# Attention scores from two fp32r parts, with the heads of a pair on the two row halves of TensorE

**Trace summary.** How to read it: one execution, slowest core, us unless ns; L and a number is a source line. 1 busy time by engine, 2 the same in 40 slices (tenths; PEclk the granted TensorE clock), 3 DMA queues, 4 the chain that set the end, 5 groups by cost and what they waited for, 6 DMA issues and landing times. The chain is left out here.

```text
span 4517.8 us, 91024 instructions
## 1 busy us (share of the span) xinstructions
PE 3761.6 (83%) x30396; PEld 2187.4 (48%) x30396; DVE 2956.7 (65%) x5304; ACT 2129.2 (47%) x3073; POOL 572.0 (13%) x368
## 2 busy tenths in 40 slices
PE   7289999999999999999993669959969996499990
PEld 4134443443444344344441348838744543389990
DVE  6288888888888888888872634452345556347773
ACT  7046666666666666666650222222222232236662
POOL 0411111111111111111110000000000000233335
PEclk9589999999999999999996679989989997699995
DMA  6301111111111111111115010000000000326663
GB/s 221 119 25 28 31 37 28 35 37 28 32 30 37 26 37 37 29 31 31 37 27 159 10 63 28 19 19 1 0 21 0 0 0 0 135 97 225 233 212 119
DMA packets 188618, 257.77 MB, mean 57 GB/s; under 512 B 72169, under 2 KB 147785, under 8 KB 182409
## 3 DMA queue, kind: packets, MB, share of 16 engines
q1 hardware_dynamic: 170781, 173.84, 13.6%
q0 software_dynamic: 17376, 78.13, 5.0%
HBM read 196.40 MB, written 68.29 MB: 59 GB/s over the span
## 5 line engine op out<-in xcount | busy, mean ns | idle before, releaser
L799 DVE TENSOR_TENSOR att_kmax<-att_kmax,again 128x512 f32<-128x512 f32 x1980 | 1322.4, 683 | 172.6 <-PE again L485 157.6
L682 ACT ACTIVATE att_prob<-score 128x1024 f32<-128x1024 f32 x1024 | 1041.2, 1021 | 564.9 <-DVE score L831 397.4
L485 PE MATMUL again<-att_q,att_k 96*128 96x512 bf16 (+3 forms) x2508 | 840.5, 362 | 127.3 <-DVE att_kmax L799 72.9
L572 PE MATMUL oacc<-att_prob,att_v 128*32 128x256 f32 (+1 forms) x8704 | 662.1, 381 | 0.0
L485 PE MATMUL score<-att_q,att_k 128*128 128x512 bf16 (+3 forms) x2434 | 626.7, 352 | 25.6 <-issue 25.0
L485 PEld LDWEIGHTS again<-att_q,att_k 96*128 96x128 bf16 x2508 | 214.7, 97 | 772.5 <-DVE att_kmax L799 567.4
L572 PEld LDWEIGHTS oacc<-att_prob,att_v 128*32 128x32 f32 x8704 | 216.3, 109 | 333.8 <-issue 295.9
L736 POOL PARTITION_ALL_REDUCE att_allmax<-att_kmax x66 | 213.4, 3234 | 1224.6 <-DVE att_kmax L799 1218.7
L781 DVE TENSOR_TENSOR again<-again,att_band 128x147 f32<-128x147 f32 (+2 forms) x726 | 258.7, 356 | 136.8 <-PE again L485 134.6
L485 PEld LDWEIGHTS score<-att_q,att_k 128*128 128x128 bf16 x2434 | 225.8, 101 | 151.0 <-issue 31.2
L491 PE MATMUL item_acc<-att_qband,att_ktab 96*128 96x32 bf16 x2822 | 195.0, 236 | 84.5 <-DMA att_qband<-q_parts 77.6
(11 more groups left out here) (262 smaller groups left out, 6594.5 us busy)
## 6 DMA issues: line engine op xcount, KB each, us to landing
att_qband<-q_parts SPq DMA_DIRECT2D x216, 64.0 KB, 2.1
att_q<-q_parts SPq DMA_DIRECT2D x216, 64.0 KB, 2.2
att_k<-k_late SPq DMA_DIRECT2D x216, 64.0 KB, 2.2
att_k<-k_early SPq DMA_DIRECT2D x216, 64.0 KB, 2.2
slots<-in_blank SPq DMA_DIRECT2D x1, 9984.0 KB, 33.5
moe_xg<-slots SPq DMA_DIRECT2D x39, 256.0 KB, 2.9
results<-moe_y SPq DMA_DIRECT2D x39, 256.0 KB, 2.2
ffn_wb<-router_rows SPq DMA_DIRECT2D x64, 128.0 KB, 3.3
```

The lines of the kernel that those rows point to most:

```text
L485: mm = nc.tensor.matmul(out[:, c - a:d - a], k[early][u][0:rows, kt * P:(kt + 1) * P], q[u][0:rows, c:d], start=True, stop=True)
L572: mm = nc.tensor.matmul(oacc[g * VC:(g + 1) * VC, a - g * QG:b - g * QG], v[u % 2][:, early, kt * VC:(kt + 1) * VC], prob[f % NPROB][:, a: ...
L682: nc.scalar.activation(prob[f % NPROB][:], score[f % 2][:], ACT.Exp, scale=0.25).then_inc(exp_done, 1)
L799: nc.vector.tensor_tensor(here, here, again[c][:], ALU.max).then_inc(again_read, 1)
```

**Timings so far.**

| what | value |
|---|---|
| time, median of 3 runs | 4518.95 us (4518.93 to 4521.84) |
| profiled execution, its time / its span | 4519.64 us / 4517.8 us |
| TensorE / VectorE / ScalarE busy | 83% / 65% / 47% |
| attention products `again` (PE, L485) | from 205.2 to 2363.8 us, 2508 matmuls, 840.5 us busy |
| attention products `score` (PE, L485) | 2434 matmuls, 626.7 us busy |
| value products (PE, L572) | 8704 matmuls, 662.1 us busy |
| maxima (DVE, L799) | 1980, mean 683 ns, 1322.4 us busy |
| band adds to `again` (DVE, L781) / to `score` (DVE, L831) | 726, 356 ns / 577, 397 ns |
| exponentials (ACT, L682) | 1024, mean 1021 ns |
| 1000 to 2000 us, the middle of attention | PE 932.52, DVE 845.01, ACT 639.97 us busy, granted clock 0.98 |

**Computes.**

```python
attn1 = jnp.einsum('bhqd,bhkd->bhqk', q, k)
attn2 = jnp.einsum('bhqd,qkd->bhqk', q, rel_k[clip(k - q, -20, 20) + 20])
attn = softmax((attn1 + attn2) / 4, axis=-1)
w1 = jnp.einsum('bhqk,bhkd->bhqd', attn, v)
w2 = jnp.einsum('bhqk,qkd->bhqd', attn, rv2)   # rv2: rel_v, placed as rel_k is
out = (w1 + w2).transpose(0, 2, 1, 3).reshape(B, S, E) @ Wo.T + bo
```

**Change tried.** Projections now write keys and queries as two fp32 parts, a high one rounded to fp32r and the remainder (the three bf16 parts of the queries stay for the band). The stacked operands have three products, 48 rows, plus the two guard rows. Heads u and u+1 share one tile: the even head lies on partitions 0 to 49, the odd one on 64 to 113. The two matmuls of the next step's scores are no longer issued together: each is issued next to one of the following head's chunks, which lies on the other row half. The value products stand between the two pairs. The ones under the key guard rows are set before the stacks are loaded. VectorE's program in the attention loop is not touched.

```diff
+        pair = [sb(f"pair{i}", [P, 2, CH], F32R) for i in range(4)]
...
+                        nc.scalar.activation(pair[n % 4][:, 0, :], acc[a][:], ACT.Identity,
+                                             bias=bias_of(key)).then_inc(high_rdy, 1)
...
+                        nc.vector.tensor_tensor(pair[n % 4][:, 1, :], full[n % 2][:], pair[n % 4][:, 0, :].bitcast(F32),
+                                                ALU.subtract).then_inc(low_rdy, 1)
...
+PAIR_ROWS = 3 * HD
+QX_ROWS, KX_ROWS = (0, 1, 0), (0, 0, 1)
+GUARD = PAIR_ROWS
+SIDE = P // 2
...
-        q = [sb(f"q{u}", [P, S], BF16) for u in range(HEADS)]
-        k = [[sb(f"k{l}{u}", [P, S], BF16) for u in range(HEADS)] for l in range(2)]
+        q = [sb(f"q{i}", [P, S], F32R) for i in range(HEADS // 2)]
+        k = [[sb(f"k{l}{i}", [P, S], F32R) for i in range(HEADS // 2)] for l in range(2)]
...
+        def rows_of(stack, u, rows):
+
+            base = SIDE * (u % 2)
+            return stack[u // 2][base + rows.start:base + rows.stop, :]
...
-                    scores_of(score[f % 2], half * HALF, (half + 1) * HALF, u, kt, P).then_inc(score_rdy, 1)
...
-                    def maximum_chunk(f, c):
+                    def score_and_maximum(f, c):
+
 
                         u, half, kt = plan[f][:3]
                         nxt = (u + 1) % HEADS
...
+                        if c == 0:
+                            score_free(f + 1, j)
 
                         pe.wait_ge(again_read, j * 2 * NS + NC + 2 * f + c - 1 + ONE)
                         a = half * HALF + c * CH
-                        scores_of(again[c], a, a + CH, nxt, kt, KS).then_inc(again_rdy, 1)
+                        su, shalf, skt = plan[(f + 1) % NS][:3]
+                        sa = shalf * HALF
+                        mine, other = segments(sa + c * CH, sa + (c + 1) * CH, CH, skt), segments(a, a + CH, CH, kt)
+                        for i in range(max(len(mine), len(other))):
+                            if i < len(mine):
+                                mm = product(score[(f + 1) % 2], sa, mine[i], su, skt, GUARDED)
+                                if c == 1 and i == len(mine) - 1:
+                                    mm.then_inc(score_rdy, 1)
+                            if i < len(other):
+                                mm = product(again[c], a, other[i], nxt, kt, PLAIN)
+                                if i == len(other) - 1:
+                                    mm.then_inc(again_rdy, 1)
...
                     for f, st in enumerate(plan):
-                        scores(f + 1, j)
-                        maximum_chunk(f, 0)
+                        score_and_maximum(f, 0)
                         if f:
                             value_products(f - 1)
-                        maximum_chunk(f, 1)
+                        score_and_maximum(f, 1)
...
```

More of the change, by code:

```diff
@@ L63, in project_qkv @@
 def project_qkv(nc, t, scratch):
-    qs, kh, kl, vs = scratch
+    qs, qx, kh, kl, vs = scratch
     with ExitStack() as ctx:
@@ L85, in project_qkv @@
         f_rdy, p1_rdy, r_rdy, p2_rdy, p3_rdy = (sem(n) for n in ("f_rdy", "p1_rdy", "r_rdy", "p2_rdy", "p3_rdy"))
+        high_rdy, low_rdy = sem("high"), sem("low")
+        pair_out = [sem(f"pair_out{i}") for i in range(4)]
         v_rdy = sem("v_rdy")
@@ L88, in project_qkv @@
         v_out, pad_out = sem("v_out"), sem("pad_out")
-        units = [(0, ("q", 0), qs, 0), (1, ("q", 1), qs, 1), (2, (0, 0), kh, 0), (2, (0, 1), kl, 0),
+        units = [(0, ("q", 0), qx, 0), (1, ("q", 1), qx, 1), (2, (0, 0), kh, 0), (2, (0, 1), kl, 0),
                  (3, (1, 0), kh, 1), (3, (1, 1), kl, 1)]
@@ L93, in project_qkv @@
         NUB = NU * CPB
+        NQ = 2
+        NQB = NQ * CPB
         def bias_of(key):
             return cols[:, key[1], 0:1] if key[0] == "q" else kbias[:, key[0], key[1]:key[1] + 1]
-        def s_slot(c, s):
-            return (c * NU + s) % 4
         sem.start()
@@ L119, in _ @@
                         for s, (_, _, dst, e) in enumerate(units):
[L121 to L124, removed]
+                            u = c * NU + s
+                            here = bass.ds(b * E + e * P, P), slice(c * CH, (c + 1) * CH)
+                            sp.wait_ge(low_rdy, b * NUB + u + 1 + ONE)
+                            sp.dma_start(dst.rearrange("a r n -> r a n")[here[0], :, here[1]],
+                                         pair[u % 4][:].bitcast(F32)).then_inc(pair_out[u % 4], 16)
+                        for e in range(NQ):
+                            m = c * NQ + e
+                            sp.wait_ge(p3_rdy, b * NQB + m + 1 + ONE)
+                            sp.dma_start(qs.rearrange("a r n -> r a n")[bass.ds(b * E + e * P, P), :, c * CH:(c + 1) * CH],
+                                         part[m % 4][:]).then_inc(part_out[m % 4], 16)
                     sp.wait_ge(v_rdy, b * CPB + CPB + ONE)
@@ L129, in _ @@
                 for i in range(4):
-                    sp.wait_ge(part_out[i], 16 * B * NUB // 4 + ONE)
+                    sp.wait_ge(part_out[i], 16 * B * NQB // 4 + ONE)
+                    sp.wait_ge(pair_out[i], 16 * B * NUB // 4 + ONE)
                 sp.wait_ge(v_out, 16 * B + ONE)
-                for dst in (qs, kh, kl):
+                for dst in (qs, qx, kh, kl):
                     sp.dma_start(dst[:, NH * HD:NHP * HD], dst[:, 0:4 * HD]).then_inc(pad_out, 16)
                 sp.dma_start(vs[NH:NHP], vs[0:4]).then_inc(pad_out, 16)
-                sp.wait_ge(pad_out, 64 + ONE)
+                sp.wait_ge(pad_out, 80 + ONE)
             @block.tensor
@@ L147, in _ @@
                             unread = [u[0] for u in units][::-1].index(a) if c else 0
-                            pe.wait_ge(p1_rdy, b * NUB + c * NU - unread + ONE)
+                            pe.wait_ge(high_rdy, b * NUB + c * NU - unread + ONE)
                             for k in range(EK2):
@@ L166, in first_part @@
                         act.wait_ge(qk_mm, b * 4 * CPB + 4 * (n // NU) + a + 1 + ONE)
-                        act.wait_ge(r_rdy, b * NUB + max(n - 1, 0) + ONE)
+                        act.wait_ge(low_rdy, b * NUB + max(n - 1, 0) + ONE)
                         nc.scalar.activation(full[n % 2][:], acc[a][:], ACT.Identity,
                                              bias=bias_of(key)).then_inc(f_rdy, 1)
-                        act.wait_ge(part_out[n % 4], b * (16 * NUB // 4) + 16 * (n // 4) + ONE)
-                        nc.scalar.activation(part[n % 4][:, 0, :], acc[a][:], ACT.Identity,
-                                             bias=bias_of(key)).then_inc(p1_rdy, 1)
+                        if n % NU < NQ:
+                            m = n // NU * NQ + n % NU
+                            act.wait_ge(part_out[m % 4], b * (16 * NQB // 4) + 16 * (m // 4) + ONE)
+                            nc.scalar.activation(part[m % 4][:, 0, :], acc[a][:], ACT.Identity,
+                                                 bias=bias_of(key)).then_inc(p1_rdy, 1)
+                        act.wait_ge(pair_out[n % 4], b * (16 * NUB // 4) + 16 * (n // 4) + ONE)
+                        nc.scalar.activation(pair[n % 4][:, 0, :], acc[a][:], ACT.Identity,
+                                             bias=bias_of(key)).then_inc(high_rdy, 1)
                     def second_part(n):
-                        act.wait_ge(r_rdy, b * NUB + n + 1 + ONE)
-                        nc.scalar.activation(part[n % 4][:, 1, :], rest[n % 2][:], ACT.Copy).then_inc(p2_rdy, 1)
+                        m = n // NU * NQ + n % NU
+                        act.wait_ge(r_rdy, b * NQB + m + 1 + ONE)
+                        nc.scalar.activation(part[m % 4][:, 1, :], rest[m % 2][:], ACT.Copy).then_inc(p2_rdy, 1)
                     for n in range(NUB):
                         first_part(n)
-                        if n:
+                        if 0 < n % NU <= NQ:
                             second_part(n - 1)
-                    second_part(NUB - 1)
             @block.vector
@@ L194, in remainder @@
                         dve.wait_ge(f_rdy, b * NUB + n + 1 + ONE)
[L195 to L199, removed]
+                        if n % NU < NQ:
+                            m = n // NU * NQ + n % NU
+                            dve.wait_ge(p1_rdy, b * NQB + m + 1 + ONE)
+                            dve.wait_ge(p3_rdy, b * NQB + max(m - 1, 0) + ONE)
+                            nc.vector.tensor_tensor(rest[m % 2][:], full[n % 2][:], part[m % 4][:, 0, :],
+                                                    ALU.subtract).then_inc(r_rdy, 1)
+                        dve.wait_ge(high_rdy, b * NUB + n + 1 + ONE)
+                        nc.vector.tensor_tensor(pair[n % 4][:, 1, :], full[n % 2][:], pair[n % 4][:, 0, :].bitcast(F32),
+                                                ALU.subtract).then_inc(low_rdy, 1)
                     def third_part(n):
-                        dve.wait_ge(p2_rdy, b * NUB + n + 1 + ONE)
```

(76 more changed lines are left out.)

**Effect.** Slower: a run takes 22.4% more time than it did.

The changed kernel took 5536.17 us (median of 4 runs, 5516.36 to 5553.5) against 4520.4 us: a ratio of 1.2245, 95% interval 1.2195 to 1.2295. The profiled execution has a span of 5521.6 us, against 4517.8.

A forecast was written before the change was run, and what follows sets the result against it. The prediction took VectorE to bound attention's band steps and TensorE its plain steps. About -90 us on plain steps, +290 us on band steps and near zero for setup and loads gave +200 us: 4720 us, range 4580 to 4860.

The forecast's parts named there:

- The side: Whole kernel: slower than before, chance 0.84; faster by over 0.2% had 0.13, within 0.2% 0.03.
- the format itself costs TensorE little: Attention score products: fp32r over 512 columns takes 395 ns, the same as bf16's 0.39 us.
- halving the array saves up to 0.2 us a plain step: Attention steps without a band, TensorE-limited: saves at most what VectorE leaves, about -90 us over 447 steps.
- The new stall in band steps: Attention band steps: second score half waits for VectorE's second-chunk maximum; about 0.5 us net, times 577, +290 us.
- Setup and load changes are near zero: Outside the attention loop: setup and loads add almost nothing to the time.

**Why the prediction was wrong.**

**The side was right and the size was not**: 4720 us was forecast, with 4860 as the upper bound, and 5536.17 was measured. The side was not luck, since the stall that was to cost most is there; but the two terms beside it, and what the clock did, were wrong.

**The main cause is TensorE's clock in attention.** It was granted 0.59 on average there (before: 0.98), that is 1.2 GHz most of the time instead of 2.4: of 1,021 steps of the loop 671 ran wholly at half clock, 12 before. By an estimate from the full-clock steps, some 590 of the 959 us by which attention grew go with the clock. The value products, which the change does not touch, show it directly: 542 ns on average instead of 381. The prediction took every length from a trace at full clock, put the clock in no term, and gave no reason why it would stay.

Two runs that lie between the kernel before and the changed one divide the 1016 us. Bf16 with 50 and 48 rows on the two row halves, in the old order, took 4678.39 us with the clock at 0.73, 157 us more than before. With fp32r in place of bf16, its projection and loads included, it was 5147.48 us and 0.63, 469 more. The new order made it 5536.17 us and 0.59, another 389. Fewer rows alone, without the row halves, cost the kernel before 786 us (5307.34, clock 0.61), and the new order alone 643 us (5164.64, clock 0.79), so what a part costs depends on what it is joined to.

**The step that failed: "the format itself costs TensorE little", and halving the array saves up to 0.2 us a plain step, together -90 us.** In its place the runs show +157 us for few rows on the halves and +469 for fp32r. Even at full clock little is saved: a stretch of plain steps took 1.455 us each instead of 1.54, but over all plain steps without products for the band the median is 1.58 against 1.54; in bf16 on the row halves, in the old order, it is 1.45, so about half of the 0.2 us was there and fp32r took it back. And more than half of all plain steps (241 of 448) ran wholly at half clock. For the format the prediction looked only at the products' length, 395 ns in fp32r, which does equal bf16's (its row of 0.39 us is two products of 384 and 128 columns, but single ones of 512 columns took 397 ns on average). The weight loads stood in the same trace, 188 ns in fp32r and 97 in bf16; in the old order on the row halves they are 262 against 98 ns. How the 469 us divide between these loads and the clock is open.

**The new stall in band steps** was forecast and is there, at 0.5 us a step net, +290 us in all. At full clock it measures 0.6 us (median 2.59 against 1.97), and the order made 389 us. Its chain was another one. The prediction had the second half of the score hang on the second chunk's maximum; with that wait moved behind it the step stayed at 2.58 us. The half score stands behind the first chunk's product and the value products: that product starts when the first maximum ends, at 1433.99 us, 0.64 us of value products begin at 1434.42, the half score follows at 1434.99, and VectorE's add at 1435.53. At half clock the same step takes 3.74 us.

**"Setup and load changes are near zero"** was 49.9 us off: from the last padding copy of the scratch to the next stage's first load it took 70.2 us instead of 32.0. The scratch is larger, in fp32, and has one array more; that this is the reason was not tested apart.

**The row halves** were not what hurt. Two heads' products do start together (at 1500.57 us both, 0.80 and 0.79 us long), and so do their weight loads (1500.56 and 1500.57). The Trainium skill, "TensorEngine Tiling (Array Packing)", section "Key Properties", says that different tiles can run weight loads and products in parallel; the trace agrees, in that pair. With few rows in bf16 the halves brought the time from 5307.34 down to 4678.39 us.

**What to carry to other kernels.**

A change that packs the same result into fewer rows of the array can cost TensorE its clock: here the gaps of the band steps took the clock, as they sometimes did before, but then it stayed at half with TensorE busy all the time. Before pricing such a change with durations from a trace, ask at which granted clock they were taken and whether the engine will still be granted it. Look at the clock by stretches in the first trace after the change, and at an instruction that was not touched: here the value products went from 381 to 542 ns on average. Price the weight loads beside the products when the number format changes. And when an engine's order is changed, read from the program which result the other engine's next instruction asks for, and everything that now stands ahead of it.

**What the runs showed of the hardware that was not expected.**

TensorE at 40.00 us busy out of 40 was granted 0.50 of its clock with products of 48 and 50 rows; with 96 and 128 rows of the same columns it was granted 1.00 between 1400 and 1440 us, at 37.54 us busy:

```profile
1400.00:1440.00 40.00, 37.54 (x366) 13.50 (x363) 34.70 (x61) 25.70 (x34) 4.70 (x3) 1.00 0.09 15
```

The Trainium skill, "TensorE: Matmul & The Clock Gate", section "What's actually happening", says that the gate goes by how busy the engine has been of late; by the profile's busy time these two stretches come out the wrong way round. The measurement decides: a busy engine in the profile does not tell the clock.

What the fewer rows change is less the fall than the return. In the kernel before, between 400 and 2300 us, the clock fell to half 7 times, each time after a gap in TensorE's work, and was back within 14 us. With the products cut to 50 and 48 rows it fell 14 times between 400 and 3100 us, after gaps in band steps that need not be so long (1.5 of 4 us in the case below; 3.4 of the 4 us from 1048 us in the kernel before), and stayed at half for 123 to 174 us each time, with TensorE busy for 98% of the stretch or more. One such stretch of that kernel:

```profile
1520.00:1524.00 4.00, 2.54 (x22) 0.98 (x25) 4.00 (x9) 2.51 (x4) 0.00 (x0) 0.92 0.03 5
1524.00:1640.00 116.00, 116.00 (x661) 39.35 (x653) 68.82 (x128) 51.00 (x74) 7.91 (x4) 0.50 0.06 15
1640.00:1660.00 20.00, 19.77 (x363) 10.95 (x362) 14.05 (x31) 10.38 (x19) 3.22 (x1) 0.84 0.16 42
```

Each of the 14 times the clock came back where the many short value-band products run (`item_acc<-att_pwin,att_vtab`, 16 columns of weights, 128 rows). The changed kernel has the same pattern in part: the clock fell in band steps with gaps, and stayed at 0.50 from 1500 to 1540 us, although plain steps had run at 1.00 from 1418 to 1432 us with the same products. So the level depends on what ran before as well as on the products that run. What it is in a product over few rows that keeps the clock down, the rows themselves or something that goes with them, is not settled by these runs.
